# Denominators spread over head rows by TensorE, inverted as exp(-ln) on ScalarE, in a linear-attention plus channel-mix kernel

### What is the reference?

```python
xn = _layernorm(x, axis=-1)
# attention, 16 heads of 64
qf = jax.nn.elu(q) + 1.0
kf = jax.nn.elu(k) + 1.0
k_sum = jnp.sum(kf, axis=-2)
denom = jnp.sum(qf * k_sum[:, :, None, :], axis=-1, keepdims=True) + EPS
kv = jnp.einsum('bhsd,bhse->bhde', kf, v)
out = jnp.einsum('bhsd,bhde->bhse', qf, kv) / denom      # then @ wo.T + bo
...
# channel mix; x_prev is x shifted by one token
xr = mu_r * x + (1.0 - mu_r) * x_prev
xk = mu_k * x + (1.0 - mu_k) * x_prev
r = jax.nn.sigmoid(jnp.einsum('btc,dc->btd', xr, W_r))
k_act = jnp.square(jax.nn.relu(jnp.einsum('btc,dc->btd', xk, W_k)))
out = r * jnp.einsum('btc,dc->btd', k_act, W_v)
```

### Which lines change?

`km` now holds each head's sum of k repeated over 64 columns, so that one matmul per 128 channels gives the denominators already spread over the head's rows; the broadcast matmuls, `bcm` and VectorE's reciprocal go. These eight matmuls follow the q units two units behind, and the first two kf units, one each. ScalarE computes `ln(denominator + 1e-6)` and then `exp(-ln)`, three units behind its work on q. VectorE multiplies `qm` by that in bf16. The square of relu moves from ScalarE to one VectorE instruction that reads the PSUM bank and ScalarE's relu. In tile 0 the mixes for k all go before those for r, and each difference is computed twice.

```diff
+def banks67(S, NT):
+
+
+    order = []
+    for ti in range(S * NT):
+        fold = ti % NT == 0 and ti > 0
+        for j in range(8):
+            if fold:
+                order.append(("M", ti // NT, j))
+            if j >= 2:
+                order.append(("den", ti, j - 2))
+        if ti == 0:
+            order.append(("ks", S - 1))
+        for j in range(8):
+            if j < 2:
+                order.append(("den", ti, 6 + j))
+            if fold:
+                order.append(("M", ti // NT, 8 + j))
+    return order
...
-    km = [sb("km%d" % s, [128, NCH * 16], BF16) for s in range(S)]
-    bcm_sb = sb("bcm_sb", [16, NCH, 128], BF16)
+    km = [sb("km%d" % s, [128, NCH, 128], BF16) for s in range(S)]
...
+    th = rl
+    lnd = [sb("lnd%d" % i, [128, 512], F32) for i in range(2)]
+    rb = [sb("rb%d" % i, [128, 512], BF16) for i in range(2)]
-    recf = sb("recf", [16, 512], F32)
-    recb = sb("recb", [16, 512], BF16)
...
+        def bank67(*unit):
+
+            i = AT67[unit]
+            if i < 2:
+                e.wait_ge(aM, 16)
+            else:
+                kind, t0, j0 = ORDER67[i - 2] if ORDER67[i - 2][0] != "ks" else ("ks", 0, 0)
+                if kind == "ks":
+                    e.wait_ge(vKM, S)
+                elif kind == "den":
+                    e.wait_ge(aLD, 8 * t0 + j0 + 1)
+                else:
+                    e.wait_ge(vM, 16 * (t0 - 1) + j0 + 1)
+            return 6 + i % 2
+
+        def den(ti, c):
+            b = bank67("den", ti, c)
+            e.wait_ge(vQF, 8 * ti + c + 1)
+            if c == 0 and ti % NT == 0:
+                e.wait_ge(vKM, ti // NT + 1)
+            e.matmul(PS[b][:, :], km[ti // NT][:, c, :], qm[:, c, 0:512], start=True, stop=True
+                     ).then_inc(pDEN, 1)
...
+                    fold(j, bank67("M", s, j))
+                if j >= 2:
+                    den(ti, j - 2)
             if ti == 0:
-                bank67((vKM, S))
-                ksum(S - 1)
-            e.wait_ge(vMIX, 8 * (ti + 1))
+                ksum(S - 1, bank67("ks", S - 1))
             for j in range(8):
-                if j == 4:
-                    b = bank67((vEPS, ti + 1))
-                    e.wait_ge(vQF, 8 * (ti + 1))
-                    if ti == 0:
-                        e.wait_ge(vKM, 1)
-                    if second:
-                        e.wait_ge(vKM, s + 1)
-                    for c in range(NCH):
-                        m = e.matmul(PS[b][0:16, :], km[s][:, c * 16:(c + 1) * 16], qm[:, c, 0:512],
-                                     start=(c == 0), stop=(c == NCH - 1))
-                    m.then_inc(pDEN, 1)
+                if j == 0:
+                    e.wait_ge(vXK, 8 * (ti + 1))
                 b = bank(ti, "kf", j)
                 for c in range(NCH):
                     m = e.matmul(b[:, :], WT["wkf"][:, c, j * 128:(j + 1) * 128], xk[q][:, c, 0:512],
                                  start=(c == 0), stop=(c == NCH - 1))
                 m.then_inc(pKF, 1)
+                if j < 2:
+                    den(ti, 6 + j)
                 if second:
-                    fold(8 + j, bank67((vM, 8 + j + 1)))
-            nbc = 0
+                    fold(8 + j, bank67("M", s, 8 + j))
             for kind, j in UNITS[16:]:
                 lo, h = (j // 2) * 128, j % 2
+                if kind == "r" and j == 0:
+                    e.wait_ge(vXR, 8 * (ti + 1))
                 if kind == "vf" and j == 0:
-                    e.wait_ge(aKA, 8 * (ti + 1))
+                    e.wait_ge(vKA, 8 * (ti + 1))
                 if kind == "at" and j == 0:
                     e.wait_ge(vQN, 8 * (ti + 1))
                     if second:
@@ -306,18 +333,11 @@
                     m = e.matmul(b[:, :], src[:, c, lo:lo + 128], w[:, c, h * 512:(h + 1) * 512],
                                  start=(c == 0), stop=(c == NCH - 1))
                 m.then_inc(done, 1)
-                if nbc < 8:
-                    if nbc == 0:
-                        e.wait_ge(vREC, ti + 1)
-                    for c in (nbc, nbc + 1):
-                        b = bank67((vQN, 8 * ti + c + 1))
-                        e.matmul(PS[b][:, :], bcm_sb[:, c, 0:128], recb, start=True, stop=True
-                                 ).then_inc(pBC, 1)
-                    nbc += 2
...
         def ksums(s, b):
+
             e.wait_ge(pKS, s + 1)
-            e.tensor_copy(km[s][0:64, 0:127:18], PS[b][0:64, 0:8])
-            e.tensor_copy(km[s][64:128, 1:128:18], PS[b][64:128, 0:8]).then_inc(vKM, 1)
+            e.tensor_copy(km[s][0:64, :, 0:64], PS[b][0:64, 0:8].unsqueeze(2).to_broadcast([64, 8, 64]))
+            e.tensor_copy(km[s][64:128, :, 64:128], PS[b][64:128, 0:8].unsqueeze(2).to_broadcast([64, 8, 64])
+                          ).then_inc(vKM, 1)
 
...
+        def mix_r(ti, c, n):
+            q = ti % 2
             e.wait_ge(vDIF, n + 1)
             e.scalar_tensor_tensor(xr[q][:, c, 0:512], diff[n % 3], mur_sb[:, c:c + 1],
-                                   XF[q][:, c, 15:527], ALU.mult, ALU.add)
+                                   XF[q][:, c, 15:527], ALU.mult, ALU.add).then_inc(vXR, 1)
+
+        def mix_k(ti, c, n):
+            q = ti % 2
+            e.wait_ge(vDIF, n + 1)
             e.scalar_tensor_tensor(xk[q][:, c, 0:512], diff[n % 3], muk_sb[:, c:c + 1],
-                                   XF[q][:, c, 15:527], ALU.mult, ALU.add).then_inc(vMIX, 1)
+                                   XF[q][:, c, 15:527], ALU.mult, ALU.add).then_inc(vXK, 1)
+
+        def mix(ti, c):
+            n = 8 * ti + 8 + c
+            mix_r(ti, c, n)
+            mix_k(ti, c, n)
+            read_by.append((vXK, 8 * ti + c + 1))
...
+            def qn(c):
+                e.wait_ge(aRB, 8 * ti + c + 1)
+                e.tensor_tensor(qm[:, c, 0:512], qm[:, c, 0:512], rb[c % 2], ALU.mult).then_inc(vQN, 1)
+
+            def kact(j):
+                n = 8 * ti + j
+                e.wait_ge(aRL, n + 1)
+                if j == 0 and ti > 0:
+                    e.wait_ge(pVF, 8 * ti)
+                e.scalar_tensor_tensor(k_act[:, j, 0:512], PS[(NU * ti + 8 + j) % NR][:, :], 0.0, rl[j % 2],
+                                       ALU.max, ALU.mult).then_inc(vKA, 1)
 
             for j in range(8):
                 n = 8 * ti + j
@@ -437,30 +481,26 @@
                 if ti == 0:
                     if j < 7:
                         dif(0, j + 1)
-                    mix(0, j)
+                    mix_k(0, j, j)
+                    read_by.append((vXK, j + 1))
                 if second:
                     folded(j)
+                if j >= 4:
+                    qn(j - 4)
             if ti == 0:
-                bank67()
-                ksums(S - 1, 6)
-            if second:
-                for j in range(4):
+                ksums(S - 1, 6 + AT67[("ks", S - 1)] % 2)
+                dif(0, 0)
+            for j in range(8):
+                kact(j)
+                if second:
                     folded(8 + j)
-            b = bank67()
-            e.wait_ge(pDEN, ti + 1)
-            e.tensor_scalar(recf, b[0:16, :], 1e-6, None, ALU.add).then_inc(vEPS, 1)
-            e.wait_ge(vEPS, ti + 1)
-            e.reciprocal(recf, recf).then_inc(vRC, 1)
-            e.wait_ge(vRC, ti + 1)
-            e.tensor_copy(recb, recf).then_inc(vREC, 1)
-            if second:
-                for j in range(4, 8):
-                    folded(8 + j)
-
-            def qn(c):
-                e.wait_ge(pBC, 8 * ti + c + 1)
-                e.tensor_tensor(qm[:, c, 0:512], qm[:, c, 0:512], bank67()[:, :], ALU.mult
-                                ).then_inc(vQN, 1)
+                if j < 4:
+                    qn(4 + j)
+                if ti == 0:
+                    if j < 7:
+                        dif(0, j + 1)
+                    mix_r(0, j, 8 + j)
+                    read_by.append((vXR, j + 1))
...
-            for c in range(4):
-                qn(c)
             gate(0)
-            qn(4)
-            qn(5)
             gate(1)
-            qn(6)
-            qn(7)
             if ti + 1 < NTILE:
                 e.wait_ge(dXF[(ti + 1) % 2], 16 * ((ti + 1) // 2 + 1))
                 edge(ti + 1)
...
+        def recip(ti, c):
+            n = 8 * ti + c
+            b = 6 + AT67[("den", ti, c)] % 2
+            e.wait_ge(pDEN, n + 1)
+            e.activation(lnd[c % 2], PS[b][:, :], AF.Ln, bias=epsden).then_inc(aLD, 1)
+            e.wait_ge(aLD, n + 1)
+            if n >= 2:
+                e.wait_ge(vQN, n - 1)
+            e.activation(rb[c % 2], lnd[c % 2], AF.Exp, scale=-1.0).then_inc(aRB, 1)
+
+        stored(e, NGG)
+        e.wait_ge(pKV, NGG)
+        e.wait_ge(gKS, NGG)
         for ti in range(NTILE):
             for j in range(8):
                 n = 8 * ti + j
@@ -544,22 +591,25 @@
                 if j >= 2:
                     e.wait_ge(vQF, n - 1)
```

(110 more changed lines are left out.)

### What did one profiled run look like?

How to read it: one execution, slowest core, us unless ns; L and a number is a source line. 1 busy time by engine, 2 the same in 40 slices (tenths; PEclk the granted TensorE clock), 3 DMA queues, 4 the chain that set the end, 5 groups by cost and what they waited for, 6 DMA issues and landing times.

```text
span 1788.9 us, 25246 instructions; the slowest of 8 cores (1785.4 to 1788.9 us)
## 1 busy us (share of the span) xinstructions
PE 1703.0 (95%) x8512; PEld 779.6 (44%) x8512; DVE 969.2 (54%) x1569; ACT 661.0 (37%) x1106; POOL 394.0 (22%) x285
## 2 busy tenths in 40 slices
PE   2999999999998999999999999999999999999997
PEld 0455555555554444444444444444444444444443
DVE  2455566556656455464555545566464555645552
ACT  2455545555553341423414133241432414234140
POOL 2466765766662000000000000000000000000000
PEclk9999999999998999999999999999999999999999
DMA  9579994454541123131221412213131221312113
GB/s 168 163 191 230 217 266 158 159 181 157 177 154 59 36 36 54 29 60 36 36 48 24 71 33 40 47 24 60 36 48 36 36 54 25 64 36 36 24 24 47
DMA packets 54253, 151.12 MB, mean 84 GB/s; under 512 B 4192, under 2 KB 24672, under 8 KB 53488
## 3 DMA queue, kind: packets, MB, share of 16 engines
q0 software_dynamic: 27664, 98.58, 26.0%
q1 hardware_dynamic: 26464, 50.94, 9.4%
HBM read 80.29 MB, written 83.89 MB: 92 GB/s over the span
## 4 chain that ended last, share of the span: by engine, by line
PE 89%; DMA 6%; DVE 2%; issue 1%; POOL 1%; ACT 0%; DVEq 0%; POOLq 0%; ACTq 0%; SPq 0%
PE B L306 38%; PE B L169 20%; PE B L288 13%; PE B L265 12%; DMA x_tm<-x 3%; DMA WT_wv<-wv 3%; PE B L314 2%; PE B L283 2%; PE B L162 1%; PE B L176 1%; DVE qm L462 1%; DMA y<-x_tm 1%; POOL x_tm L587 0%; PE B L189 0%; DVE xk L406 0%
## 5 line engine op out<-in xcount | busy, mean ns | idle before, releaser
L603 POOL DMA_DIRECT2D y<-yt x64 | 54.3, 849 | 1173.4 <-DVE yt L481 1107.8
L564 ACT ACTIVATE th<-B 128x512 f32<-128x512 f32 x128 | 76.5, 597 | 565.3 <-PE B L306 565.2
L306 PE MATMUL B<-M,qm 128*128 128x512 bf16 x1024 | 240.3, 380 | 28.5 <-DVE qm L462 28.5
L169 PE MATMUL B<-WT_wk,XF 128*128 128x512 bf16 x1024 | 235.2, 383 | 11.1 <-DMA WT_wk<-wk 11.0
L306 PE MATMUL B<-WT_wr,xr 128*128 128x512 bf16 x1024 | 244.4, 382 | 0.0
L306 PE MATMUL B<-WT_wvf,k_act 128*128 128x512 bf16 x1024 | 242.2, 379 | 0.0
L169 PE MATMUL B<-WT_wv,XF 128*128 128x512 bf16 x1024 | 235.0, 383 | 7.4 <-DMA WT_wv<-wv 7.4
L288 PE MATMUL B<-xk,WT_wkf 128*128 128x512 bf16 x1024 | 229.7, 382 | 7.7 <-DVE xk L406 7.7
L265 PE MATMUL B<-XF,WT_wq 128*128 128x512 bf16 x1024 | 224.8, 379 | 0.0
L471 DVE SCALAR_TENSOR_TENSOR u<-th,B 128x512 f32<-128x512 f32 x128 | 87.8, 686 | 220.1 <-PE B L306 220.1
L306 PEld LDWEIGHTS B<-M,qm 128*128 128x128 bf16 x1024 | 99.2, 98 | 153.2 <-issue 36.2
(11 more groups left out here) (63 smaller groups left out, 1603.4 us busy)
## 6 DMA issues: line engine op xcount, KB each, us to landing
x_tm<-x SPq DMA_DIRECT2D x64, 512.0 KB, 4.0
y<-x_tm POOLq DMA_DIRECT2D x64, 512.0 KB, 3.9
y<-yt POOLq DMA_DIRECT2D x64, 512.0 KB, 5.6
xnt<-XF POOLq DMA_DIRECT2D x16, 1024.0 KB, 5.8
XF<-xnt SPq DMA_DIRECT2D x16, 1024.0 KB, 5.5
WT_wk<-wk POOLq DMA_DIRECT2D x2, 1024.0 KB, 29.5
WT_wv<-wv POOLq DMA_DIRECT2D x2, 1024.0 KB, 43.9
WT_wo<-wo POOLq DMA_DIRECT2D x1, 2048.0 KB, 17.8
```

What stands on the lines that cost most here:

```text
L169: m = e.matmul(PS[bank][:, :], XF[q][:, c, lo:lo + 128], WT[w][:, c, h * 512:(h + 1) * 512], start=(c == 0), stop=(c == NCH - 1))
L306: m = e.matmul(b[:, :], src[:, c, lo:lo + 128], w[:, c, h * 512:(h + 1) * 512], start=(c == 0), stop=(c == NCH - 1))
L564: e.activation(th[j % 2], PS[(NU * ti + AT[("r", j)]) % NR][:, :], AF.Tanh, scale=0.5).then_inc(aTH, 1)
L603: e.dma_start(y_h[gg // NG, (gg % NG) * 128:(gg % NG + 1) * 128, :], yt[gg % 2], accum_op=ALU.add).then_inc(dY[gg % 2], 16)
```

### How fast was the old version?

| | before |
|---|---|
| median time of 3 runs | 1794.09 us (1792.99 to 1794.68) |
| the profiled execution's own time | 1790.39 us |
| its span | 1788.9 us |
| TensorE matmul busy | 1703.0 us (95%) |
| VectorE busy | 969.2 us (54%) |
| ScalarE busy | 661.0 us (37%) |
| share of TensorE in the chain that ended last | 89% |

### What happened to the run time?

The changed kernel takes 1814.6 us against 1793.54 us before (medians of four executions each). The kernel is 1.1% slower, outside the forecast range.

The account below looks back on a forecast made before the run. The prediction took TensorE as the limit in the sixteen tiles: 59 us gone, 50 us of new stall back, some 3 us from tile 0, so about 12 us faster, 1782 us, range 1754 to 1808.

Parts of the forecast that it names:

- the fold in the second sequence may lose 1 or 2 us: In the tile of the second sequence that holds the fold: a possible loss of 1 or 2 us.
- the rule of a plain tile: A denominator matmul waits for the Ln two denominators back, so TensorE waits 0.5 to 0.8 us in about five units.
- The gain: TensorE per tile: 1.9 us from fewer small matmuls plus the first attention unit's 1.8 us wait; 3.7 us, 59 us altogether.
- The price in a plain tile: New TensorE stall behind ScalarE's added Ln, Exp and table load: 2.3 to 4.8 us per tile, likeliest 3.1, or 50 us.
- Tile 0: The 7.7 us wait for xk in tile 0 should shrink by about 4 us.
- The rival named: ScalarE's instructions hardly overlap, table load wholly in the stall: each tile loses 4.6 against 3.7 us gained; about 1806 us; slower 0.27.

### Why was the prediction wrong?

The measured outcome is 21 us slower, where 12 us faster was forecast. Its main cause is one tile of sixteen: tile 8, in which `wo` is folded into `M`, went from 78.94 to 99.71 us. There six of the eight denominator matmuls had to wait for ScalarE's Ln of the one just before, because the folds between them took every second turn of the two small PSUM banks. With the denominators of that tile one unit further behind the q units, and nothing else changed, the tile took 79.18 us and the kernel 1792.6 us, as much as before the change. With the denominators of a tile without a fold forced into one bank, that tile went from 75.64 to 95.74 us and the kernel to 1833.82 us.

- *The step that failed: "the fold in the second sequence may lose 1 or 2 us".* It lost 20.8 us. The forecast took the rule of a plain tile, that a denominator waits for the Ln two denominators back, for all tiles. The turns had to be written out for the tile that mixes folds and denominators: fold, denominator, fold, denominator on two banks leaves the denominators one bank. Eight matmuls fewer, taken at the forecast's 0.24 us each, save 1.9 us; TensorE's waits in that tile went from 1.9 us to 16.8 us. That makes 13.0 us of the 20.8.
- *What was not in the sum at all: TensorE's clock.* The other 7.8 us, by difference, are slower matmuls; five units of the tile that follow a wait show 6.1 us of it, with 2.5 to 3.3 us from start to start in place of 1.73. While TensorE waited 1.9 to 3.5 us ahead of five denominators in turn, the granted clock averaged 0.71 from 1183.47 to 1211.28 us, between its levels of 1.2 and 2.4 GHz, and q units of 1.89 us took up to 3.50 us. In the run with the added distance it was 1.00. No run kept the waits and the full clock, so the split into 13.0 and 7.8 us is worked out and not measured apart. The Trainium skill, "TensorE: Matmul & The Clock Gate", "A second HAM failure mode: psum-queue depth-cycling", says that short idle times between matmul groups while PSUM banks are cycled can make the clock swing between its two levels. The 0.71 here, a mean that lies between the levels, agrees; a plain tile, with one wait of 1.78 us and four of 0.5 us, stayed at 1.00.
- *The gain was nearly right: 3.7 us per plain tile forecast, 3.6 us by difference.* The wait of the first attention unit, 28.5 us over the kernel, is gone, and sixteen small matmuls became eight. The 3.6 us are the new waits of 3.8 us less the 0.25 us by which the tile got longer.
- *The price in a plain tile was a little low: 3.1 us forecast, 3.8 us measured.* ScalarE's unit of Relu, Exp, Ln, Exp takes 2.61 us, within the forecast 2.4 to 2.8, against TensorE's 1.94. The table load between Tanh and Ln fell wholly into the chain: with Ln replaced by Identity, which needs no load, a plain tile took 74.22 us in place of 75.64, and the kernel 1792.9 us. So gain and price nearly cancel in a plain tile: 75.39 us before, 75.64 us after, where 0.6 us faster was forecast.
- *Tile 0 was forecast to gain 4 us and lost 0.3 us.* The 7.7 us wait for xk went, but VectorE's work was only moved: the first r unit waits 4.0 us for xr, and the small sum of k, which takes a turn in the same two banks, waits 2.2 us for an Ln. TensorE's waits in the tile sum to 9.5 us, against 9.4 us before.
- *The rival named* was that ScalarE's instructions hardly overlap, the table load falls wholly into the stall, and each plain tile loses 4.6 us. Both conditions came about (the overlap is 0.09 us), but the loss was 3.8 us and hardly more than the gain. That the kernel got slower, as this rival said, has another cause, tile 8.

The rest of a plain tile's price, the 2.4 us of waits that stay without the table load, is put down to ScalarE's pace from its timeline alone, which has no idle time there; no run took work off ScalarE. Whether the added distance and the missing load give their gains together was not tried either.

### What carries over to other kernels?

When two buffers rotate among several kinds of work, write out the turns for every mixture that occurs, the one-off tile too: a second kind of item in the rotation can halve the buffers of the first. Then the distance at which it is consumed must cover the in-order engine's whole queue ahead of the release, here Relu, Exp and Ln of about 2 us. A single tile that breaks the overlap can cost more than the whole change was to gain, here 20.8 against 12 us, the more so when TensorE's clock falls in it as well.

### What did the runs show of the hardware?

- A function table load costs 1.28 us and here little besides: the Exp before it ends at 1103.73, the load runs from 1103.74, the Ln starts at 1105.04, and taking the load away shortened the tile by 1.42 us. The Trainium skill, "ScalarE: Activation LUTs", "What ACT_TABLE_LOAD costs", adds a drain of about 1.38 us to each switch, 2.66 us in all; this trace shows no such drain, and the measurement decides.
- From the end of ScalarE's Ln to the start of the matmul that waits for it lie 0.24 to 0.25 us, in the plain tile and in tile 8. Where two engines take turns, as in tile 8, this is paid on each turn.
- Independent instructions on ScalarE overlap by 0.09 us: an Exp from 1107.13 of 0.63 us, the next Ln at 1107.67. A dependent one starts about 0.14 us after the end of the one before.
- The product of qm with the reciprocals takes 0.41 us with both operands in bf16 in SBUF; with an f32 operand in PSUM it took 0.68 us.
- A releaser in a trace is the event that came last before the start, not always the one waited for: most of the 38.1 us put down to qm are ScalarE's Ln, which ended some 0.25 us before the matmul.
